# A convolution of eight taps in three half-length products, and a new order of the engines' work in an audio tower

### Which function is being tuned?

```
# 1. convolution: 8 taps, 128 -> 64 features, over 248 windows
out[b, l, k] = sum_f sum_d x[b, l + f, d] * filt[f, d] * W_k[f, d, k]
h = relu(out + b_k)
# 2. attention: h = h + attn(layernorm(h)), a delta-rule recurrence over the 248 tokens
r, k, v = xr @ W_r, xk @ W_k, xv @ W_v        # x* are mixes of a token and the one before it
w = DECAY_SCALE * sigmoid(tanh(xw @ A_w) @ B_w + b_w);  a = sigmoid(xa @ A_a @ B_a + b_a)
g = sigmoid(xg @ A_g) @ B_g
S = S * exp(w_t) + (S @ -kk_t) (kk_t * a_t)^T + v_t k_t^T;   o_t = S r_t     # S is 64 x 64
attn = (groupnorm(o) * gn_w + gn_b + sum(r * k * r_k) * v) * g @ W_o
# 3. mixture: h = h + ffn(layernorm(h)), 8 experts, the best 2 of each token
xn = layernorm * gamma + beta;   w_full = softmax of the two best of (xn @ Wr + br), else 0
y = sum_e (gelu(xn @ W1[e] + b1[e]) @ W2[e] + b2[e]) * w_full[e]             # 64 -> 128 -> 64
```

### Which lines change?

- The convolution is done by parity of the position. The copies out of PSUM put the even and odd positions of x into tiles of their own. With even taps E and odd taps O, three products of half the length are made: (x_even + x_odd) with E (4 taps), x_odd with O - E (4 taps), and x_even with the differences across neighbouring pairs (5 taps). Adding the first to the second gives the even outputs, and adding it to the third gives the odd ones. GpSimd makes x_even + x_odd, ScalarE moves the first product with the bias, VectorE adds it to the other two, and ScalarE's ReLU reads the sum from SBUF. A half-length product of two sequences has the same width (248) as one product of before.
- An up-projection's two halves both wait until both of their banks have been read.
- The projection for reading (W_r) and the bias of the down-projection are made one after the other, each as two 64x64 blocks on different rows and columns. The gates of the second pair of sequences move to partitions 0 and 64 for this.
- The residuals h_tm and h2 and the gate gT are kept in two alternating buffers; three copies go.
- The lists of the engines have new orders. Levels up to z2 of q0's recurrence, q1's second layernorm and all of q2's experts move into the iteration before; there are 18 iterations where there were 19.

```diff
-        xT = sb("xT", QUAD, 256)
+        xT, x_sum = sb("xT", QUAD, 2, P), sb("x_sum", QUAD, P)
+        w_diff, w_step = sb("w_diff", TAPS // 2, D), sb("w_step", TAPS // 2 + 1, D)
+        conv_sum, h_pre = sb("conv_sum", T), sb("h_pre", 2, T)
         hT = sb("hT", COLS)
-        h_tm, h_res = sb("h_tm", COLS), sb("h_res", COLS)
+        h_tm, h2 = sb("h_tm", 2, COLS), sb("h2", 2, COLS)
...
             @of_quad
+            def sum_x(q):
+                pool.wait_ge(S["xT_ready_v"], nth(q, "xT_ready_v"))
+                pool.wait_ge(S["xT_ready_s"], nth(q, "xT_ready_s"))
+                nc.gpsimd.tensor_tensor(x_sum[:], xT[:, :, 0, :], xT[:, :, 1, :], ALU.add).then_inc(S["x_summed"], 1)
...
             @of_quad
-            def conv(q, b, taps):
-
-                if b == 0 and 0 in taps:
-                    pe.wait_ge(S["xT_ready_v"], nth(q, "xT_ready_v"))
-                    pe.wait_ge(S["xT_ready_s"], nth(q, "xT_ready_s"))
-                if b == 1 and 0 in taps and exists(shifted(q, -3)):
-                    pe.wait_ge(S["ffn_ready"], nth(shifted(q, -3), "ffn_ready"))
+            def conv(q, part, taps):
+
+                if 0 in taps:
+                    if part == 0:
+                        pe.wait_ge(S["x_summed"], nth(q, "x_summed"))
+                    if part == 1:
+                        pe.wait_ge(S["xT_ready_v"], nth(q, "xT_ready_v"))
+                        pe.wait_ge(S["xT_ready_s"], nth(q, "xT_ready_s"))
+                        if exists(shifted(q, -3)):
+                            pe.wait_ge(S["ffn_ready"], nth(shifted(q, -3), "ffn_ready"))
+                w = (wconv[:, ::2, :], w_diff, w_step)[part]
+                count = (4, 4, 5)[part]
+                at = (0, 0, T)[part]
                 for f in taps:
                     for a in range(2):
-                        last = mm(bank[6 + b][dup[a], 0:T], wconv[:, f, :], xT[:, 2 * a + b, f:f + T],
-                                  start=(f == 0), stop=(f == TAPS - 1))
-                if TAPS - 1 in taps:
+                        data = (x_sum[:, 2 * a:2 * a + 2, :], xT[:, 2 * a:2 * a + 2, 1, :], xT[:, 2 * a:2 * a + 2, 0, :])[part]
+                        last = mm(bank[6 + (part > 0)][dup[a], at:at + T].rearrange("p (b n) -> p b n", b=2), w[:, f, :],
+                                  data[:, :, f:f + T // 2], start=(f == 0), stop=(f == count - 1), skip_group_check=True)
+                if part != 1 and count - 1 in taps:
                     last.then_inc(S["conv_done"], 1)
 
...
-            @of_quad
-            def project_r(q):
-                pe.wait_ge(S["mix_r"], nth(q, "mix_r"))
-                pe.wait_ge(S["g1_act"], nth(q, "g1_act", 1))
-                mm(bank[2][:], bd[:, W_R, :], xm[:, M_R, :], start=True, stop=True).then_inc(S["r_proj"], 1)
+            def read_and_bias(q, p):
+
+                if q is not None:
+                    if later(q):
+                        pe.wait_ge(S["st_ready"], nth(before(q), "st_ready"))
+                        pe.wait_ge(S["r_ready"], nth(before(q), "r_ready"))
+                    pe.wait_ge(S["mix_r"], nth(q, "mix_r"))
+                    for r in range(2):
+                        last = mm(bank[1][dup[r], :], block(W_R, r), xm[dup[r], M_R, :], start=True, stop=True)
+                    last.then_inc(S["r_proj"], 1)
+                if p is not None:
+                    if exists(shifted(p, 2)):
+                        pe.wait_ge(S["conv_summed"], nth(shifted(p, 2), "conv_summed"))
+                    if exists(shifted(p, 1)):
+                        pe.wait_ge(S["bonus_ready"], nth(shifted(p, 1), "bonus_ready"))
+                    pe.wait_ge(S["gatesT_ready"], nth(p, "gatesT_ready"))
+                    for r in range(2):
+                        mm(bank[7][dup[1 - r], :], b_down[dup[r], :], gateT[dup[r], :], start=True, stop=False,
+                           skip_group_check=True)
...
-            @of_quad
-            def bias_down(q):
-                if exists(shifted(q, 2)):
-
-                    pe.wait_ge(S["h_ready"], nth(shifted(q, 2), "h_ready"))
-                if exists(shifted(q, 1)):
-                    pe.wait_ge(S["bonus_ready"], nth(shifted(q, 1), "bonus_ready"))
-                pe.wait_ge(S["gatesT_ready"], nth(q, "gatesT_ready"))
-                mm(bank[7][:], b_down[0:2 * EXPERTS, :], gateT[0:2 * EXPERTS, :], start=True, stop=False, skip_group_check=True)
 
...
             @of_quad
             def up(q, e):
@@ -743,9 +766,9 @@
                         pe.wait_ge(S["hats_ready"], nth(shifted(q, 1), "hats_ready"))
                     else:
                         pe.wait_ge(S["h2_ready"], nth(q, "h2_ready"))
+                else:
+                    pe.wait_ge(S["act_done"], nth(q, "act_done", 2 * e))
                 for a in range(2):
-                    if e > 0:
-                        pe.wait_ge(S["act_done"], nth(q, "act_done", 2 * e - 1 + a))
                     mm(bank[4 + a][:], w_up[dup[a], e, :], xnT[dup[a], :], start=True, stop=True).then_inc(S["up_done"], 1)
 ...
@@ iteration(i) of TensorE
                 turn_x(q0, 0)
-                down(q3, 5)
-                level_z(q1, 0)
-                down(q3, 6)
-                level_y(q1, 1)
-                level_t(q1, 0)
-                turn_x(q0, 1)
-                down(q3, 7)
-                level_z(q1, 1)
-                conv(q0, 0, range(0, 2))
-                conv(q0, 0, range(2, 5))
-                turn_ffn(q3)
-                level_t(q1, 1)
-                level_y(q1, 2)
-                conv(q0, 0, range(5, 8))
-                level_z(q1, 2)
-                conv(q0, 1, range(0, 2))
                 turn_xn(q2)
                 level_t(q1, 2)
+                turn_x(q0, 1)
                 level_y(q1, 3)
                 router(q2)
-                conv(q0, 1, range(2, 5))
-                conv(q0, 1, range(5, 8))
                 level_z(q1, 3)
+                conv(q0, 0, range(0, 2))
+                conv(q0, 0, range(2, 4))
+                conv(q0, 1, range(0, 2))
+                conv(q0, 1, range(2, 4))
+                conv(q0, 2, range(0, 2))
+                conv(q0, 2, range(2, 5))
+                level_y(q1, 4)
+                hat(q1, 0, bh)
+                level_t(q1, 3)
                 turn_h(q0)
-                hat(q1, 0, bh)
-                level_y(q1, 4)
-                level_t(q1, 3)
+                chunk_r(q1, 0)
                 hat(q1, 1, kh)
+                level_z(q1, 4)
                 chunk_bonus(q1)
-                level_z(q1, 4)
-                chunk_r(q1, 0)
+                chunk_sa(q1, 0)
+                chunk_state(q1, 0)
                 gates(q2)
-                chunk_sa(q1, 0)
                 chunk_o(q1, 0)
-                chunk_state(q1, 0)
-                up(q2, 0)
                 chunk_r(q1, 1)
-                turn_x1(q0)
                 chunk_sa(q1, 1)
                 chunk_state(q1, 1)
                 chunk_o(q1, 1)
+                up(q2, 0)
                 chunk_r(q1, 2)
-                up(q2, 1)
+                turn_x1(q0)
                 chunk_sa(q1, 2)
                 chunk_state(q1, 2)
                 chunk_o(q1, 2)
                 chunk_r(q1, 3)
-                bias_down(q2)
                 chunk_sa(q1, 3)
-                up(q2, 2)
+                up(q2, 1)
                 chunk_o(q1, 3)
-                down(q2, 0)
                 if i == 0:
                     late_weights()
+                read_and_bias(q0, q2)
                 project_wa(q0)
+                project_wk(q0)
+                up(q2, 2)
+                norms(q0)
+                down(q2, 0)
+                project_v(q0)
+                project_g(q0)
                 up(q2, 3)
-                project_wk(q0)
                 down(q2, 1)
-                norms(q0)
+                down(q2, 2)
+                turn_inverse_norms(q0)
                 up(q2, 4)
-                project_g(q0)
-                project_v(q0)
-                project_r(q0)
-                turn_inverse_norms(q0)
-                down(q2, 2)
                 projections_3(q0)
                 down(q2, 3)
                 head_norm(q1)
                 up(q2, 5)
                 scores(q0, 0)
+                scores(q0, 1)
+                down(q2, 4)
+                out_proj(q1)
+                scores_n(q0)
                 up(q2, 6)
-                down(q2, 4)
-                scores(q0, 1)
-                scores_n(q0)
-                up(q2, 7)
-                out_proj(q1)
                 level_y(q0, 0)
                 x_first(q0)
+                down(q2, 5)
+                level_z(q0, 0)
+                up(q2, 7)
+                level_y(q0, 1)
+                level_t(q0, 0)
+                down(q2, 6)
+                level_z(q0, 1)
+                down(q2, 7)
+                level_y(q0, 2)
+                level_t(q0, 1)
+                turn_ffn(q2)
+                level_z(q0, 2)
 
...
```

(185 more changed lines are left out.)

98 lines of the change are left out of this document (39 added, 59 removed).

### What did one profiled run look like?

One profiled execution on the slowest core, in us unless ns is written; L12 is line 12 of the kernel. 1 busy time (PEld: TensorE's weight loads), 2 busy tenths in 40 slices (PEclk: granted clock), 3 DMA queues, 4 the chain that ended last, 5 costly groups with the idle time before them and its releaser, 6 DMA issues.

```text
span 1118.1 us, 36264 instructions
## 1 busy us (share of the span) xinstructions
PE 991.1 (89%) x16006; PEld 585.6 (52%) x16006; DVE 788.5 (71%) x1668; ACT 595.1 (53%) x1038; POOL 118.8 (11%) x74
## 2 busy tenths in 40 slices
PE   4697999898999999999999999999999999997855
PEld 2364646556464655556464655646464655645321
DVE  1637677785868777786878778686878778695532
ACT  2344565555656564665656455665656455563322
POOL 1001110100111010011111010011111010010000
PEclk9788999999999999999999999999999999998968
DMA  3000141413215141322414131321515131321532
GB/s 123 1 22 2 36 138 30 116 60 88 75 35 148 30 124 55 103 61 68 112 32 153 30 116 59 94 70 46 138 30 153 30 117 39 88 77 22 142 96 75
DMA packets 68701, 84.82 MB, mean 76 GB/s; under 512 B 18624, under 2 KB 35008, under 8 KB 68544
## 3 DMA queue, kind: packets, MB, share of 16 engines
q1 hardware_dynamic: 68544, 82.50, 26.2%
HBM read 77.90 MB, written 4.59 MB: 74 GB/s over the span
## 4 chain that ended last, share of the span: by engine, by line
PE 59%; ACT 21%; DVE 10%; issue 7%; DMA 0%; POOL 0%; POOLq 0%; DVEq 0%; ACTq 0%; SPq 0%
PE psum L749 10%; PE psum L406 7%; PE psum L756 6%; PE psum L377 5%; PE psum L563 3%; ACT L878 3%; PE psum L578 3%; ACT hid L1038 2%; PE psum L473 2%; PE psum L629 2%; PE psum L668 2%; PE psum L584 2%; ACT L1038 2%; ACT L973 2%; PE psum L734 2%
## 5 line engine op out<-in xcount | busy, mean ns | idle before, releaser
L1038 ACT ACTIVATE hid<-psum,rest 128x512 f32<-128x512 f32 x256 | 165.6, 688 | 136.7 <-PE psum L756 83.4
L749 PE MATMUL psum<-xnT,w_up 64*128 64x512 f32 x512 | 180.0, 660 | 12.6 <-ACT hid L1038 12.6
L1415 DVE TENSOR_TENSOR hid<-hid,gate_in 128x512 f32<-128x512 f32 x256 | 168.0, 685 | 29.1 <-ACT hid L1038 16.7
L756 PE MATMUL psum<-hid,rest 128*64 128x512 f32 x512 | 138.9, 623 | 6.9 <-DVE hid L1415 6.8
L355 POOL TENSOR_TENSOR st<-st,first 128x8 f32<-128x8 f32 x32 | 57.9, 1811 | 644.1 <-DVE st L1150 644.1
L406 PE MATMUL psum<-xT,first 128*64 128x248 f32 x1024 | 122.7, 383 | 2.1 <-ACT xT L888 2.1
L1284 DVE TENSOR_TENSOR Y<-psum,rest 128x512 f32<-128x512 f32 x80 | 54.9, 686 | 55.7 <-PE psum L563 55.7
L749 PEld LDWEIGHTS psum<-xnT,w_up 64*128 64x128 f32 x512 | 58.4, 188 | 58.4 <-ACT hid L1038 49.3
L406 PEld LDWEIGHTS psum<-xT,first 128*64 128x64 f32 x1024 | 69.3, 138 | 32.4 <-issue 2.5
L1294 DVE COPY sa<-psum 128x128 f32<-128x128 f32 x64 | 18.6, 291 | 78.1 <-PE psum L629 78.1
L1175 DVE SCALAR_TENSOR_TENSOR xm<-delta,first,x1T 128x512 f32<-128x512 f32 x96 | 70.0, 745 | 0.6
(11 more groups left out here) (192 smaller groups left out, 1921.3 us busy)
## 6 DMA issues: line engine op xcount, KB each, us to landing
gate_in<-gate_rows SPq DMA_DIRECT2D x128, 512.0 KB, 5.3
xin<-in_x SPq DMA_DIRECT2D x16, 512.0 KB, 3.8
out<-y SPq DMA_DIRECT2D x64, 62.0 KB
front<-in_front SPq DMA_DIRECT2D x1, 865.0 KB, 6.9
rest<-in_rest SPq DMA_DIRECT2D x1, 633.0 KB, 7.7
w_up<-in_up SPq DMA_DIRECT2D x1, 512.0 KB, 8.9
gate_rows<-gateT SPq DMA_DIRECT2D x16, 32.0 KB, 1.6
first<-in_first SPq DMA_DIRECT2D x1, 336.0 KB, 4.3
```

The source lines that it names most:

```text
L749: mm(bank[4 + a][:], w_up[dup[a], e, :], xnT[dup[a], :], start=True, stop=True).then_inc(S["up_done"], 1)
L756: last = mm(bank[7][dup[a], :], w_down[:, e, :], hid[:, e % 2, a, :], start=False, stop=(e == EXPERTS - 1), skip_group_check=True)
L1038: activation(hid[:, e % 2, a, :], bank[4 + a][:], ACT.Gelu, bias=b_up[:, e:e + 1]).then_inc(S["act_done"], 1)
L1415: tt(hid[:, e % 2, a, :], hid[:, e % 2, a, :], gate_in[:, e % GATE_SLOTS, a, :], ALU.mult).then_inc(S["weighted"], 1)
```

### How long did it take before?

| | |
|---|---|
| median of 3 runs | 1133.82 us (1118.09 to 1135.14) |
| the profiled execution | 1119.92 us |
| its span in the profile | 1118.1 us |
| TensorE (PE) busy | 991.1 us, 89% |
| TensorE loading weights (PEld) | 585.6 us, 52% |
| VectorE (DVE) busy | 788.5 us, 71% |
| ScalarE (ACT) busy | 595.1 us, 53% |
| GpSimd (POOL) busy | 118.8 us, 11% |
| share of TensorE in the chain that ended last | 59% |

### What did the forecast say?

TensorE was taken as the bound: 4.7 us saved less 0.5 us idle cut a group from 63.0 to 58.8 us; sixteen groups (67 us) plus 10 gave 77 us, so 1052 us against the 1133.8 median, range 1025 to 1085.

### What happened to the run time?

New time over old: 0.9479, so faster.

The changed kernel takes 1066.06 us (median of 4 runs, 1063.12 to 1067.89); the ratio to the kernel before is 0.9479, with a 95% interval of 0.9386 to 0.9571. The ratio is that of the mean times, with three runs of the kernel before (1118.09, 1121.25 and 1133.82 us); a fourth, of 1135.14 us, counts as slow and is left out. The profiled execution took 1067.89 us, with a span of 1066.1 us against 1118.1 us before.

The account below looks back on a forecast made before the run.

Parts of the forecast that it names:

- the joint wait: Up-projection: all pairs at about 1.08 us instead of 1.36 once both halves wait for both banks, saving 2.2 us a group.
- 4.2 us a group: Steady group: 4.7 us of TensorE work saved, less 0.5 us more idle, taking it from 63.0 to 58.8 us.
- the convolution in shorter products: Convolution on TensorE: 13 taps of equal width in place of 16 save 3/16 of 7.6 us, 1.4 us a group.
- the shared slot: Reading projection and bias product, about 1.12 us each, share one slot as four 64x64 quarters, saving 1.1 us a group.
- more idle time on TensorE: TensorE's 3.7 us idle a group grows by 0.5 us, from exposed GELU waits and a longer convolution chain.
- 77 us forecast: Whole kernel, profiled state: 67 us from sixteen groups plus perhaps 10 from the shorter pipeline, off 1119.9 us.
- the direction: Whole kernel: chances of 0.93 for faster by over 2%, 0.05 for within 2%, 0.02 for slower by over 2%.
- that TensorE's work counts: Steady group: work taken from TensorE, busy 59.3 of 63.0 us, counts in full if other engines' chains fit beneath it.
- sixteen groups: Whole kernel: the saving of a group, 63.0 to 58.8 us, counts sixteen times and gives 67 us.
- the ends: Start and end of the kernel: a shorter pipeline with work drawn from the drain gives perhaps 10 us more.

### Why the kernel became faster, and less than predicted

**The main cause.** A steady group fell from 63.34 to 60.29 us, 3.05 us, because work left TensorE's list and because the new orders fill more of TensorE's waits. The runs divide that up: 1.30 us come from the new orders and the alternating buffers (with only these the group is 62.04 us), 0.90 us from putting the bias product and the reading projection on different quarters of the array in one slot (with the bias moved to a slot of its own the group is 61.19 us), 0.86 us from the convolution in three half-length products (with the direct one it is 61.15 us), and 0.00 us from the joint wait of the up-projections (without it 60.28 us). For the whole kernel the span went from 1118.1 to 1088.3 us with orders and buffers alone, and to 1066.1 us with the rest. So about half of the gain is order: 29.8 of 52.0 us by the spans, and by the times 2.4% with orders and buffers alone (ratio 0.9764) of 5.2% in all (0.9479). Which of its many moves, or of the three copies left out, carries the 1.30 us was not divided further. What the traces show of it is that TensorE's idle time fell from 3.7 to 3.0 us a group, that the up-projections' pairs got shorter (10.9 to 9.5 us busy), and that the direct convolution, which the old order cut into four runs, takes 6.9 us in one run where it took 7.6.

**How much of the hit was luck.** The prediction gave 4.2 us a group: 1.4 for the convolution in shorter products, 1.1 for the shared slot, 2.2 for the joint wait, less 0.5 for more idle time on TensorE. Measured are 0.86, 0.90 and 0.00 us for the three, and 1.30 us for the orders and buffers, for which the sum had no term in a steady group; the idle time did not grow but fell by 0.1 us. Of the 77 us forecast for the profiled execution 52.0 came. The time still lies 14 us from the 1052 that were named, partly because an unforecast gain stood in for part of the largest term: by an estimate from these numbers (13 steady distances of 1.30 us more) it would have been about 1083 us without that gain, just inside the range of 1025 to 1085.

**Right in the main: the direction, and that TensorE's work counts.** The prediction took TensorE's list as the bound in the steady state. The parts that take products off it add up to within 0.01 us (60.29 + 0.86 + 0.90 against 62.04), so neither hides the other. It is not the whole bound, though. Over three steady groups, the chain that ended last spends 39 us a group on TensorE before and 30 us after, while its time on VectorE grows from 5 to 16 us and that on ScalarE falls from 16 to 6; with the orders and buffers alone TensorE has 34 us and VectorE 15, so this shift is mostly the order's. In the changed kernel it leaves TensorE at 584.4 us and comes back at 610.1, through ScalarE, VectorE and GpSimd. The convolution and the shared slot lie outside that stretch, the up-projection whose longer pair cost nothing lies inside it. This fits what each part was worth, but is read from the chain and was not tried.

**Right in kind, too large in size: the convolution.** Its gain was put at 1.4 us a group, 3/16 of 7.6 us. On TensorE it is 1.25 us (5.60 us against 6.85 in one run of products), and 0.3 us of that goes into a wait: the transposition of h now comes 0.74 us after its neighbour where it came after 0.44, since h has to pass through an addition on VectorE. Measured by putting the direct convolution back: 0.86 us.

**Right: the shared slot.** Its gain was put at 1.1 us and measured at 0.90. The prediction let the bias product and the reading projection, about 1.12 us each, share one slot as 64x64 blocks. The four blocks took 1.00 us together, where the two products had taken 1.05 and 0.96 us from their start to the next product's. By the Trainium skill, "TensorE: Matmul & The Clock Gate", Part 3 (Packing small matmuls — row/col tiling), matmuls in different tiles of the array run concurrently; the trace agrees, with records of the two products starting 0.1 us apart and lasting 0.6 us each.

**Wrong: the up-projections.** The prediction put the largest term, 2.2 us a group, on making both halves of an up-projection wait until both banks are read, because pairs that began together lasted 1.13 us and pairs that began apart 1.44 to 1.70 us. That step failed. A pair that starts apart is a wait drawn as work: the second half begins when the GELU has emptied its bank, under either rule, and the first half only fills the time before. In the kernel before, the GELU of one such pair's second bank ended at 613.24 us and the load of that half's weights started at 613.30. With only the joint wait put into the kernel before, TensorE's busy time fell from 59.7 to 58.1 us a group, most of what the term had said, and the group went from 63.3 to 63.7 us: the 1.6 us came back as idle time (1.11 us ahead of one pair where it had been 0.41). The new order had something to gain there, since it gives TensorE other products to do in that time. So what arrived came by way of the order, within its 1.30 us, and nothing by the rule it was booked under; in the new order, too, the group is 60.28 us without the joint wait.

The Trainium skill says in "Perfetto Trace Analysis", Identifying the Most-Contended Engine, that matmul busy time is a poor measure of how close a kernel is to its limit; its reason is that pipelined instructions look smaller in a trace, where here a wait made them look longer. That busy time misleads, these runs show as well: 1.6 us less busy time made the group 0.3 us longer, and with xa mixed earlier busy time fell from 56.8 to 56.1 us while the group stayed at 60.30.

**Wrong: how often a group's gain counts.** The prediction multiplied 4.2 us by sixteen groups, 67 us. From the transposition of x that opens the third group to that of the sixteenth there are 13 steady distances, and these shrank by 43.7 us together (from 828.8 to 785.1): 13 x 3.05 = 39.7, and 4 us because two of the distances before were longer than the rest (64.6 and 67.2 us, the latter with a granted clock of 0.95), three of the changed kernel only slightly (60.5 to 60.9 us). The first two groups and the drain stand outside the count.

**Nearly right: the ends.** One iteration less and work drawn from the drain were to bring 10 us and brought 8.3, by two opposite terms. From the last group's turn of x to the end it is 156.3 us instead of 178.5, since there is one iteration less. Against that, the third group's x is turned at 124.8 us instead of 110.9, and what the order put there is the first levels of the first group's recurrence, which wait on each other while there is no other group's work to fill TensorE (that this is the reason was read from the lists and not tried); the granted clock (the number behind GpSimd's in these rows) is 0.67 there where it was 0.85 in the first stretch before (first row the kernel before, second the changed one):

```profile
6.40:53.80 47.40, 28.36 (x312) 17.03 (x313) 20.10 (x36) 14.71 (x25) 3.39 (x2) 0.85 0.12 42
...
7.40:68.50 61.10, 37.89 (x470) 24.02 (x470) 24.12 (x42) 16.69 (x30) 4.67 (x3) 0.67 0.07 26
```

That clock is not the same in every execution: with the own-bank wait put back, which leaves the order as it is, it is 0.79 from 7 to 65 us, where the changed kernel's trace has 0.68, and the third turn comes at 119.6 us, 5.2 us earlier; the old order varies as well, with 107.7 us in the run with the joint wait instead of 110.9. So some us of this term are those of one execution. The run with orders and buffers alone shows the same two, 157.9 and 123.6 us, so both belong to the order. Together: 43.7 + 8.3 = 52.0 us, the difference of the spans.

**Not what it looked like: xa.** xa and xw are two of VectorE's mixes of a token and the one before it. In the changed kernel the projection of xa starts 0.73 us after that of xw, beside which it used to run. It looked like a cost of the new order. With xa mixed one item earlier they start together, and the group is 60.30 us: the next product waits for the tanh of xw, 1.77 us after the projection's start instead of 1.76.

### What carries over to other kernels?

Before a longer instruction is booked as work to be saved, look for when its last part could have started: two halves that overlap less than elsewhere are a wait that is counted as busy, and a stricter wait only moves it into the idle column. Such time is won, if at all, by placing other work there. Before a unit's list is called the bound, look at where the chain that ended last leaves it: what is saved inside such a stretch may be worth nothing. Take a gain per group times the steady distances alone, and price the filling and the draining from their own rows, since an order that shortens the drain may lengthen the fill.

### What did the runs show of the hardware?

The parts of this change add up to within 0.01 us a group (62.04 us measured, 62.05 summed). That the two shortenings do not hide each other was seen in this kernel alone.

A change between shapes of product had a price on TensorE. Three transpositions of four records each, one behind the other, and the product behind them, in the run with the direct convolution:

```profile
625.20 0.66 PE L377 MATMUL psum<-first,bh 128*128 128x128 f32 x4
625.69 0.60 PE L377 MATMUL psum<-first,X 128*128 128x128 f32 x4
626.13 0.60 PE L377 MATMUL psum<-first,hT 128*128 128x128 f32 x4
626.66 0.34 PE L615 MATMUL psum<-v_tm,NA 64*64 64x64 f32 x8
```

The second is followed after 0.44 us by one of its own shape, the third after 0.53 us by one of another shape: 0.09 us for the change. In the changed kernel the first transposition of such a pair is followed after 0.50 us by one of its own shape (558.78 to 559.28 us), and the same transposition after 0.59 us where another shape comes next (598.53 to 599.12).
